# A graph network kernel: softmax in two groups of two pairs, with new orders on every engine

### What does this kernel compute?

```python
h = relu(layernorm(x))
for W, b in ((W1, b1), (W2, b2)):
    h = relu(adj @ (h @ W) + b)
x = x + adj @ (h @ W3) + b3

h = relu(layernorm(x))
q, k = split(h @ Wqk, 2); v = h @ Wv
w = mask / sqrt(256) * sum(q * (adj @ (k * mask)), axis=features)
x = x + softmax(w, axis=nodes) * v
```

### What does the change do?

The softmax goes in two groups: pairs 0 and 1, then pairs 3 and 2. The first group's scores are turned ahead of `tg:5` and `tg:4`, and its result is turned back between `v:1` and `v:0`; the second group follows. GpSimd's adding of b3 to pairs 1 and 3 goes graph by graph; `o2_lo:1` moves from VectorE to GpSimd, `aT_lo:2` stays there but later; `aT_hi:0` and `aT_hi:1` move from VectorE to ScalarE and `aT_hi:3` the other way. PSUM banks and the order of stores are new. The order of loads is unchanged.

```diff
--- before.py
+++ after.py
@@ -25,13 +25,13 @@
 EPS = 1e-5
 BANKS = 8
 EARLY_PAIRS = 1
-BY_CHUNK = {"o1": (0, 1, 2, 3), "o2": (0, 1, 2, 3)}
+BY_CHUNK = {"o1": (0, 1), "o2": (1, 2)}
 WHOLE_IN_PSUM = {"o1": (2, 3), "o2": (3,)}
 T_BY_GRAPH = (2,)
 UNSCALED = (0, 1)
 CENTERED_ON_DVE = (1,)
 WEIGHTS = ("w1", "w2", "w3", "wv")
-SOFTMAX = ((0, 1, 2, 3),)
+SOFTMAX = ((0, 1), (3, 2))
 
 
 
@@ -39,34 +39,34 @@
 
 
 STORE_ORDER = """
-graph:4 pair:1 graph:5 pair:0 graph:7 graph:6
+pair:1 graph:4 pair:0 graph:6 graph:5 graph:7
 """
 SP_ORDER = """
 x:0 x:1 first:0 adj:1 weight:w1 weight:w2 x:3 adj:3 weight:w3 x:2 adj:2 qk:0 qk:1 b3:0 weight:wv
 """
 PE_ORDER = """
-warm:12 zT:0/5 zT:1/7 o1:0/2 o1:1/4 s2:0/3 s2:1/1 zT:3/0 o2:0/2 o2:1/7 o1:3/1 zT:2/4 s3:0/0 s2:3/6 x1:0/2 o1:2/5
-o2:3/1 s3:1/2 s2:2/4 x1:1/5 s3:3/2 o2:2/1 m:0/5 h2T:0/6 x1:3/4 m:1 h2T:1/1 s3:2/3 agg:0/2 agg:1/0 x1:2/7 h2T:3/6 t:0/5
-t:1/4 t:3/2 h2T:2/0 agg:3/3 agg:2/4 tg:4/7 tg:5/5 v:4/6 turn_w:0/2 v:3/7 v:1/5 v:0/1 turn_p:0/0 v:2/4 v:5/3 v:7/5
-v:6/1
+warm:12 zT:0/0 zT:1/1 o1:0/3 o1:1/4 s2:0/1 s2:1/6 zT:3/0 o2:0/1 o2:1/5 o1:3/2 zT:2/7 s3:0/0 s2:3/1 x1:0/3 o1:2/6
+o2:3/5 s3:1/0 s2:2/3 x1:1/7 s3:3/0 o2:2/4 m:0/7 x1:3/2 m:1 h2T:0/5 s3:2/3 h2T:1/1 agg:1/4 agg:0/5 x1:2/2 h2T:3/0 t:0/3
+t:1/2 t:3/1 h2T:2/0 agg:3/7 agg:2/3 turn_w:0/6 tg:5/4 tg:4/7 v:1/5 turn_p:0/6 v:0/0 turn_w:1/7 v:2/2 v:3/3 v:4/4
+turn_p:1/0 v:5/1 v:6/2 v:7/3
 """
 ACT_ORDER = """
-center:0 zT_hi:0 w_hi:w2 zT_hi:1 o1:0 w_hi:w3 o1:1 h:3 s2:0 aT_hi:2 s2:1 zT_hi:3 h:2 o2:0 o2_hi:1 qk_hi:0 o1:3 o1_hi:3
-o2:1 s3_hi:0 aT_hi:3 zT_hi:2 qk_hi:1 s2:3 o1_hi:2 o1:2 o2_hi:3 s3_hi:1 o2:3 h2:0 s2:2 h2m_hi:0 s3_hi:3 o2:2 h2:1
-h2m_hi:1 h2T_hi:0 h2T_hi:1 s3_hi:2 m_hi:0 h2:3 agg:0 agg:1 h2m_hi:3 h2T_hi:3 h2:2 h2m_hi:2 h2T_hi:2 agg:3 agg:2 exp:0
-p_col:0 scale_v:0
+center:0 zT_hi:0 w_hi:w2 zT_hi:1 o1:0 aT_hi:0 o1:1 w_hi:w3 h:3 aT_hi:1 s2:0 s2:1 zT_hi:3 o2:0 h:2 o2_hi:1 o1:3 o1_hi:3
+o2:1 s3_hi:0 zT_hi:2 s2:3 qk_hi:0 qk_hi:1 aT_hi:2 o1:2 o1_hi:2 o2_hi:3 s3_hi:1 o2:3 h2:0 s2:2 h2m_hi:0 s3_hi:3 o2:2
+h2:1 h2m_hi:1 h2T_hi:0 s3_hi:2 m_hi:0 h2:3 h2T_hi:1 agg:0 h2T_hi:3 agg:1 h2m_hi:3 h2:2 h2m_hi:2 h2T_hi:2 agg:3 agg:2
+exp:0 p_col:0 exp:1 scale_v:0 p_col:1
 """
 DVE_ORDER = """
-stats1:0 aggr1:0 stats1:1 minus_mean:0 aggr1:1 scale_aT:0 aT_hi:0 center:1 scale_aT:1 w_hi:w1 w_lo:w1 zT_lo:0 stats1:3
-zT_lo:1 aggr1:3 o1_hi:0 o1_lo:0 shift1:3 o1_hi:1 o1_lo:1 stats1:2 aggr1:2 aT_hi:1 aT_lo:0 w_lo:w3 shift1:2 zT_lo:3
-w_hi:wv w_lo:wv o2_hi:0 o1_lo:3 s3_lo:0 zT_lo:2 x1:0 o2_lo:1 stats2:0 aggr2:0 o1_lo:2 shift2:0 s3_lo:1 o2_lo:3 x1:1
-stats2:1 aggr2:1 h2m_lo:0 s3_lo:3 shift2:1 o2_hi:2 x1:3 stats2:3 aggr2:3 h2m_lo:1 h2T_lo:0 shift2:3 s3_lo:2 m_lo:0
-x1:2 stats2:2 aggr2:2 h2T_lo:1 weigh:0 shift2:2 h2T_lo:3 weigh:3 weigh:2 weigh:1 h2m_lo:2 h2T_lo:2 weigh:7 weigh:6
-weigh:4 weigh:5 least:0 p_row:0 out:4 out:3 out:2 out:5 out:7 out:6
+stats1:0 aggr1:0 stats1:1 minus_mean:0 aggr1:1 scale_aT:0 center:1 scale_aT:1 w_hi:w1 w_lo:w1 zT_lo:0 stats1:3 zT_lo:1
+aggr1:3 o1_hi:0 o1_lo:0 shift1:3 o1_hi:1 o1_lo:1 stats1:2 w_lo:w3 aT_lo:0 aggr1:2 w_hi:wv shift1:2 zT_lo:3 w_lo:wv
+o2_hi:0 o1_lo:3 s3_lo:0 zT_lo:2 x1:0 stats2:0 aT_hi:3 aggr2:0 o1_lo:2 shift2:0 s3_lo:1 o2_lo:3 x1:1 stats2:1 aggr2:1
+h2m_lo:0 s3_lo:3 shift2:1 o2_hi:2 x1:3 stats2:3 aggr2:3 h2m_lo:1 h2T_lo:0 shift2:3 s3_lo:2 m_lo:0 x1:2 stats2:2
+aggr2:2 h2T_lo:1 weigh:0 shift2:2 h2T_lo:3 weigh:3 weigh:2 weigh:1 h2m_lo:2 h2T_lo:2 weigh:7 least:0 weigh:6 p_row:0
+weigh:4 weigh:5 least:1 out:2 p_row:1 out:3 out:4 out:5 out:6 out:7
 """
 POOL_ORDER = """
-pow1:0 pow1:1 w_lo:w2 pow1:3 pow1:2 aT_lo:2 o2_lo:0 add_b3:0 aT_lo:1 qk_lo:1 add_b3:1 pow2:0 minus_mask:0 add_b3:3
-aT_lo:3 qk_lo:0 pow2:1 o2_lo:2 pow2:3 add_b3:2 h2m:3 pow2:2 h2m_lo:3 add_v:0
+pow1:0 pow1:1 w_lo:w2 minus_mask:0 pow1:3 pow1:2 aT_lo:1 o2_lo:0 b3:3 add_b3:0 b3:6 o2_lo:1 qk_lo:1 b3:2 pow2:0
+aT_lo:3 qk_lo:0 aT_lo:2 b3:7 pow2:1 o2_lo:2 pow2:3 add_b3:2 h2m:3 pow2:2 h2m_lo:3 add_v:0
 """
 
 
@@ -328,6 +328,11 @@
                 pool.tensor_tensor(x_pair[p][:], x_pair[p][:], b3_all[:].unsqueeze(1).broadcast_to([P, GB, F]),
                                    ALU.add).then_inc(b3_added[p], GB)
 
+            def add_b3_graph(n):
+                p, g = divmod(n, GB)
+                b3_ready(p, g + 1)
+                pool.tensor_tensor(x_pair[p][:, g], x_pair[p][:, g], b3_all[:], ALU.add).then_inc(b3_added[p], 1)
+
             def aT_low(p):
                 pool.wait_ge(aT_hi_made[p], 1)
                 pool.tensor_tensor(aT_lo[p][:], aT[p][:], aT_hi[p][:].bitcast(F32), ALU.subtract).then_inc(aT_lo_made[p], 1)
@@ -352,8 +357,8 @@
                 pool.tensor_tensor(x_pair[p][:], x_pair[p][:], agg[p][:], ALU.add).then_inc(early_out_made, 1)
 
             step = {"minus_mask": negate_mask, "w_lo": weight_low, "qk_lo": qk_low, "pow1": lambda p: power(1, p), "pow2": lambda p:
-                    power(2, p), "add_b3": add_b3, "aT_lo": aT_low, "o2_lo": o2_low, "h2m": h2m_whole, "h2m_lo": h2m_low, "add_v":
-                    add_v}
+                    power(2, p), "add_b3": add_b3, "b3": add_b3_graph, "aT_lo": aT_low, "o2_lo": o2_low, "h2m": h2m_whole, "h2m_lo":
+                    h2m_low, "add_v": add_v}
             for name, at in steps_of(POOL_ORDER):
                 step[name](at)
 
```

### What does the profiler show before the change?

The page is one execution under the profiler, slowest core; times in us unless marked ns, Lnnn a source line. Parts: engine busy times, 40 slices in busy tenths (PEclk is TensorE's granted clock), DMA queues, the critical chain, the costliest instruction groups (busy, mean ns, idle before and its releaser), DMA issues.

```text
span 56.6 us, 1173 instructions; the slowest of 8 cores (55.4 to 56.6 us)
## 1 busy us (share of the span) xinstructions
PE 50.8 (90%) x395; PEld 47.0 (83%) x395; DVE 41.0 (72%) x130; ACT 36.3 (64%) x78; POOL 24.9 (44%) x31
## 2 busy tenths in 40 slices
PE   1998876999999999999999999999999999999600
PEld 0332765999999999999999999999999998989500
DVE  2059909989999405998698979998998995338600
ACT  4403335399879999919999799699958840342000
POOL 4006500850091498199899617685491000006200
PEclk9999999999999999999999999999999999999995
DMA  0598899996000000000000000000000000002790
GB/s 0 181 311 88 230 337 309 298 301 248 25 0 12 0 0 0 0 0 0 6 0 0 12 0 0 0 0 0 0 0 0 0 0 0 12 0 93 279 364 6
DMA packets 3029, 4.40 MB, mean 78 GB/s; under 512 B 336, under 2 KB 1488, under 8 KB 3024
## 3 DMA queue, kind: packets, MB, share of 16 engines
q1 hardware_dynamic: 3024, 4.33, 25.2%
HBM read 3.28 MB, written 1.05 MB: 77 GB/s over the span
## 4 chain that ended last, share of the span: by engine, by line
PE 78%; DMA 10%; SPq 3%; DVE 2%; issue 1%; DVEq 0%
PE psum L672 65%; DMA w_raw<-in_w 10%; PE psum L761 6%; PE psum L712 3%; PE psum L796 3%; SPq L249 1%; DVE x_pair L630 1%; DVE w_hi L484 1%; SPq L255 1%; SPq L252 1%; PE psum L844 0%; PE psum L850 0%; DVEq L629 0%
## 5 line engine op out<-in xcount | busy, mean ns | idle before, releaser
L316 POOL TENSOR_TENSOR rstd<-mv,minus_half 128x2 f32<-128x2 f32 x8 | 6.4, 798 | 9.3 <-DVE mv L509 9.1
L500 DVE BATCH_NORM_STATS2 stats<-x_pair 128x6 f32<-128x256 f32 x16 | 5.9, 413 | 2.2 <-DMA x_pair<-in_x 2.1
L366 ACT ACTIVATE h<-x_pair,shift,rstd 128x256 f32<-128x256 f32 x12 | 6.6, 598 | 0.9 <-DVE shift L516 0.7
L328 POOL TENSOR_TENSOR x_pair<-x_pair,b_all 128x512 f32<-128x512 f32 x4 | 5.6, 1403 | 0.1
L672 PE MATMUL psum<-w_hi,feat_hi 128*128 128x256 f32 x32 | 5.4, 290 | 0.0
L684 PE MATMUL psum<-zeros 128*128 128x512 bf16 x12 | 4.1, 515 | 1.2 <-DVE zeros L476 1.2
L352 POOL TENSOR_TENSOR x_pair<-x_pair,agg 128x512 f32<-128x512 f32 x1 | 1.3, 1292 | 8.7 <-ACT agg L464 8.7
L672 PE MATMUL psum<-w_hi,feat_lo 128*128 128x256 f32 x32 | 5.1, 283 | 0.0
L672 PE MATMUL psum<-w_lo,feat_hi 128*128 128x256 f32 x32 | 5.1, 283 | 0.0
L672 PEld LDWEIGHTS psum<-w_lo,feat_hi 128*128 128x128 f32 x32 | 4.4, 191 | 0.0
L672 PEld LDWEIGHTS psum<-w_hi,feat_lo 128*128 128x128 f32 x32 | 4.4, 191 | 0.0
(11 more groups left out here) (108 smaller groups left out, 151.3 us busy)
## 6 DMA issues: line engine op xcount, KB each, us to landing
x_pair<-in_x SPq DMA_DIRECT2D x4, 256.0 KB, 4.5
w_raw<-in_w SPq DMA_DIRECT2D x3, 256.0 KB, 6.0
qk<-in_qkT SPq DMA_DIRECT2D x2, 256.0 KB, 7.5
out<-x_pair SPq DMA_DIRECT2D x4, 128.0 KB, 2.2
out<-x_pair SPq DMA_DIRECT2D x2, 256.0 KB, 2.4
aT<-in_adjT SPq DMA_DIRECT2D x3, 128.0 KB, 6.1
wv_raw<-in_wv SPq DMA_DIRECT2D x1, 256.0 KB, 7.3
first<-in_first SPq DMA_DIRECT2D x1, 134.0 KB, 3.1
```

The lines of the kernel that those rows point to most:

```text
L316: pool.tensor_tensor(rstd[p][:], mv[p][:, :, 1], minus_half[:], ALU.pow).then_inc(rstd_made[layer], 1)
L328: pool.tensor_tensor(x_pair[p][:], x_pair[p][:], b3_all[:].unsqueeze(1).broadcast_to([P, GB, F]), ALU.add).then_inc(b3_added[p], GB)
L366: nc.scalar.activation(dst[p][:, g], x_pair[p][:, g], ACT.Relu, bias=shift[p][:, g:g + 1], scale=rstd[p][:, g:g + 1]).then_inc(made, 1)
L500: last = nc.vector.bn_stats(stats[p][:, g, 0:6], x_pair[p][:, g, :])
```

### How fast was the old version?

| what | value |
|---|---|
| time, median of 2 runs | 58.19 us (57.88 to 58.51) |
| profiled execution: its own time | 58.35 us |
| profiled execution: span of the slowest core | 56.6 us (cores 55.4 to 56.6) |
| TensorE busy | 50.8 us, 90% of the span |
| VectorE busy | 41.0 us, 72% |
| ScalarE busy | 36.3 us, 64% |
| GpSimd busy | 24.9 us, 44% |
| granted TensorE clock of the eight cores | 0.988 to 1.000 |
| HBM read, written | 3.28 MB, 1.05 MB |

### What happened to the run time?

Change in run time: +1.0%.

The changed kernel takes 58.92 us (median of 19 runs), and the kernel before took 58.49 us in the 18 runs that stood beside it. The ratio is 1.0103 with a 95% interval from 1.0066 to 1.0141: slower by 1%, within the 2% that count as same.

The account below looks back on a forecast made before the run. The prediction took TensorE to bound the kernel where the change acts. It added 0.41 us for two further turns and took off 0.2 us for the last store: 58.19 + 0.41 - 0.2 = 58.4 us, range 57.6 to 59.2 us.

Parts of the forecast that it names:

- TensorE bounds the kernel, and doing half of the softmax earlier removes no wait of TensorE: TensorE, gapless mid-kernel, holds the chain from 8.91 to 53.36 us; the softmax is already hidden behind the v products.
- Two further turns cost 0.41 us, what the first two cost in the chain: On TensorE's path: one more turn of scores and one more turn back, together 0.41 us.
- the forecast's price of a turn of scores, 0.26 us: On TensorE: a further turn of scores costs what the first does, 0.26 us, four columns hardly cheaper than eight.
- its price of a turn back, 0.15 us: On TensorE: a further turn back of the softmax result costs what the first does, 0.15 us.
- The stores of the first two pairs start some two microseconds earlier, and the last one then lands 0.2 us sooner: Behind the last v product: earlier stores leave less traffic around the last one, which may land about 0.2 us sooner.
- The strongest way to a slower end, GpSimd late with the low part of o2: Second pair's o2 low part, 1.29 us on busy GpSimd, delays TensorE some 1.4 us: 59.8 us; slower by over 2%: 0.12.
- The start is unchanged: At the start: loads keep their order and TensorE's first weight product waits for a load, so no change.
- the sum: Whole kernel: 58.19 + 0.41 for the turns - 0.2 for the last store = 58.4 us.

### Why was the prediction right, and where its steps missed?

The forecast was no change, 58.4 us against 58.19 us, and a range from 57.6 to 59.2 us. The measured ratio of 1.0103 puts the changed kernel at 58.19 x 1.0103 = 58.8 us: inside, 0.4 us above the forecast. The main cause of the 0.6 us between the kernels is in two halves. About 0.27 us lie outside the span and come with GpSimd's longer program: the time of a run less the span of its slowest core is 2.06 us with it and 1.79 us without. That program adds b3 to two pairs graph by graph and makes one low part more, three operations more in all. The time outside the span was 2.04 us with that program alone put into the kernel before, and 1.82 us with it alone taken out of the changed kernel. The other half is in the span, at its end: 0.20 us are the two further turns on TensorE, and 0.21 us are the last store, queued behind the one of graph 5. Against these stand a last stretch that came out 0.16 us shorter and a start that came out 0.09 us shorter, both within their scatter, so that the mean span rose by 0.17 us and that of the slowest core by 0.22 us (56.50 to 56.71 us, mean of 20 and 14 runs). That makes 0.5 us. The 0.6 us of the ratio come from another set of runs of the kernel before, with an interval from 0.4 to 0.8 us, so the last 0.1 us needs no cause.

- **TensorE bounds the kernel, and doing half of the softmax earlier removes no wait of TensorE.** The first half is right: from the first product of layer 2 to the turning of the last pair's h2 it (the long middle) takes 31.10 us before and 31.11 us after. The second half missed a small wait. The one turn of scores before waited for the last score, which VectorE had written at 47.42 us (start us, us, engine, line, what, and in brackets the idle time ahead):

```profile
47.34 0.08 DVE L610 DVE_READ_ACCUMULATOR agg<-psum,minus_mask,agg 128x1 f32 x1
```

```profile
47.02 0.31 PEld L672 LDWEIGHTS psum<-wv_hi,feat_lo 128*128 128x128 f32 x2
47.49 0.08 PEld L844 LDWEIGHTS psum<-ident,w_col 128*8 128x8 f32 x1 [0.16 <-issue]
47.62 0.19 PEld L672 LDWEIGHTS psum<-wv_hi,feat_hi 128*128 128x128 f32 x1
```

The product behind a pair of loads starts 0.24 us behind them where nothing stands between; here it was 0.60 us, so the turn pushed it back by 0.36 us. Each of the new turns of scores pushes by 0.10 us, and the last score of the second group was there at 48.33 us, 0.50 us ahead of its turn. About 0.26 us of waiting are gone. Whether two groups were needed for that, or only a later place of the one turn, wasn't tried.

- **Two further turns cost 0.41 us, what the first two cost in the chain.** Mis-sized: together with the wait that went they cost 0.20 us. A turn back pushes the next product by 0.35 to 0.36 us in both kernels, with eight rows or with four. Before that is 0.36 + 0.36 = 0.72 us, after it is 2 x (0.10 + 0.35) = 0.90 us. So the second turn of scores and the second turn back cost 0.45 us by themselves, and the wait gave back 0.26 us. That this is near the forecast's 0.41 us is luck: the forecast's price of a turn of scores, 0.26 us, was mostly that wait, and its price of a turn back, 0.15 us, left out 0.20 us. With each turn issued twice in a row, the kernel before grew by 0.08 us only, so the price is that of the place and not of the columns.
- **The stores of the first two pairs start some two microseconds earlier, and the last one then lands 0.2 us sooner.** The first is mis-sized: from the last output's end, the store of pair 1 is issued 3.07 us ahead instead of 2.11 us, and that of pair 0 1.78 us instead of 1.03 us, so under one microsecond earlier each; the very first store stands 3.07 us ahead where it was 2.89 us. The second isn't shown. From the end of the last issue the span ended 1.90 us later instead of 2.06 us, but the stores of before gave 1.97 us in the kernel before with each turn issued twice and 1.93 us in the one with GpSimd's longer program, and the new ones gave 1.91, 1.92 and 1.94 us in three variants. That is under 0.1 us, where single cores scatter from 1.75 to 2.32 us. And the step missed that the stores' new order costs time: the last issue ended 0.63 us behind the last output instead of 0.42 us, as the store of graph 6 stands ahead of that of graph 5. With those two exchanged and nothing else changed, it ended 0.36 us behind, and the ratio was 1.0055 instead of 1.0103. The Trainium skill, in "DMA: Bandwidth & Descriptors", section "Latency and other measured facts", says that a lighter load of HBM makes the fixed cost of a transfer smaller. The runs here lean that way at most: 1.99 us in the mean of three kernels with the stores of before, 1.92 us in four with the new ones and 1.82 us in the one with the stores in order, all inside the scatter of single cores.
- **The strongest way to a slower end, GpSimd late with the low part of o2.** It didn't come. GpSimd is busy for 9.42 of 10 us there now, and TensorE has no gap. What does hold TensorE up is b3 added to the whole of pair 1 in one piece, 1.34 us of GpSimd ahead of a layernorm's scale: with GpSimd's work as before in the changed kernel, TensorE's long middle grew by 0.45 us.
- **The start is unchanged.** Right within its scatter: 11.96 and 11.87 us to the first product of layer 2, mean of eight cores.
- **The step that failed by leaving something out:** the sum took the time of the run as the span and a constant. The part outside the span grew by 0.27 us, more than the further turns or the queue of stores cost. That the total still came within 0.4 us is luck in part, as the turns counted 0.21 us too high against a queue of stores of 0.21 us that was left out.

### What carries over to other kernels?

Compare the time of a run with the span of its slowest core, for every kernel, before looking for a difference in the rows: a part of a loss can lie where there are no rows, and more instructions on an engine off the critical path may be what it goes with. A small operation put between long products is priced by its place, with any wait in front of it, and a second one in the same place is nearly free. Take the wait out of that price before it is used for a further one elsewhere. A queue that issues stores in a fixed order should name them in the order in which they are written, the last two or three above all.

### What did the runs show of the hardware?

The time outside the span has two levels in these eight kernels, whatever TensorE, VectorE and ScalarE do: 1.79 to 1.82 us with 31 GpSimd operations in the profile, 2.03 to 2.06 us with 34. Twelve more instructions elsewhere (1185 against 1173, with two softmaxes in the old orders) left it at 1.80 us. VectorE, which has one operation less with the low part given to GpSimd, doesn't set the level: it has 130 operations in kernels of either, and 127 to 133 in all. Whether it is the number of GpSimd's instructions, their kind or a limit that they cross wasn't tried, nor is it known whether the time lies ahead of the span or behind it. The semaphore updates in the traces don't show it: on all cores of all eight kernels the last one stands 1.91 to 2.00 us behind the last instruction, and kernels of both levels reach 1.95 us. The queues for instructions moved the same in both, by part 3 of the pages of before and after, which have these two lines alike but for the share of one:

```profile
q8 instruction: 3, 0.05, 0.3%
q14 instruction: 2, 0.02, 0.1%
```

The Trainium skill, in "Runtime: NRT & Kernel Launch", section "The ~15µs preamble/postamble breakdown", puts a barrier across the engines ahead of the kernel and one behind it that waits for all engines to be done. No run here shows that GpSimd's longer program makes either of them longer.

A small transpose costs TensorE 0.35 us in the midst of a stream of products when its operand is the row of probabilities (four or eight of them), and 0.10 us when it is four score columns. The loads around one of each in the changed kernel (start us, us):

```profile
48.12 0.19 PEld L677 LDWEIGHTS psum<-wv_hi,feat_hi 128*128 128x128 f32 x1
...
48.58 0.30 PEld L677 LDWEIGHTS psum<-wv_hi,feat_lo 128*128 128x128 f32 x2
48.83 0.08 PEld L849 LDWEIGHTS psum<-ident,w_col 128*4 128x4 f32 x1
48.93 0.19 PEld L677 LDWEIGHTS psum<-wv_hi,feat_hi 128*128 128x128 f32 x1
```

```profile
47.05 0.19 PEld L677 LDWEIGHTS psum<-wv_hi,feat_hi 128*128 128x128 f32 x1
...
47.53 0.31 PEld L677 LDWEIGHTS psum<-wv_hi,feat_lo 128*128 128x128 f32 x2
47.97 0.13 PEld L855 LDWEIGHTS psum<-ident,p_row 4*128 4x128 f32 x1
48.12 0.19 PEld L677 LDWEIGHTS psum<-wv_hi,feat_hi 128*128 128x128 f32 x1
```

A v product takes 0.72 us from its first load to the next one's. From 48.12 to 48.93 us is 0.81 us, with a turn of scores between; from the first load of v:1 at 47.05 us to 48.12 us is 1.07 us, with a turn back between, and its load stands 0.44 us behind the start of the pair of loads ahead of it, where the turn of scores came 0.25 us behind its own. That isn't a wait for its operand, since the row of probabilities was ready at 47.40 us (start us, us), and what it is stays open:

```profile
47.13 0.27 DVE L627 TENSOR_SCALAR p_row<-e_row,e_inv 4x128 f32<-4x128 f32 x1
```
